# Packing fifteen constant loads into two and moving one weight load in an eight-core attention kernel

## What was changed

The fifteen constant tensors become two, one float32 and one bf16, laid out side by side by the host, with one transfer for each; the tiles of before become slices of the two. `load_w(1)`, the load of the second pair's weights, moves from the start of GpSimd's program to behind the square of the fourteenth tile's keys (KT is 16, so i == 13).

```diff
+WF = [8, 8, 1024, 8, 8, 128, 2, 1, 1, 1, 8]
+WB = [2, 160, 32, 128]
+CF, CB = sum(WF), sum(WB)
+def spans(widths):
+    return [(sum(widths[:i]), n) for i, n in enumerate(widths)]
...
+    cf_d = di("const_f", [128, CF])
+    cb_d = di("const_b", [128, CB], BF16)
...
+    cf = sbt(es, "cf", [128, CF], F32)
+    cb = sbt(es, "cb", [128, CB], BF16)
+    (bq_sb, bk_sb, bvb_sb, mur_sb, muk_sb, ident32_sb, selab_sb, onec_sb, maskprev_sb,
+     epsv_sb, xbT_f) = [cf[:, o:o + n] for o, n in spans(WF)]
+    csb_sb, sel_sb, ones32_sb, onesr_sb = [cb[:, o:o + n] for o, n in spans(WB)]
...
-    CONST_N = 15
+    CONST_N = 2
...
             load_x_f32(0)
-            for dst, src in ((bq_sb, bq_d), (bk_sb, bk_d), (bvb_sb, bvb_d),
-                             (mur_sb, mur_d), (muk_sb, muk_d), (ident32_sb, ident32_d),
-                             (selab_sb, selab_d), (onec_sb, onec_d),
-                             (maskprev_sb, maskprev_d), (epsv_sb, epsv_d),
-                             (csb_sb, csb_d), (sel_sb, sel_d), (ones32_sb, ones32_d),
-                             (onesr_sb, onesr_d), (xbT_f, xbT_d)):
-                sp.dma_start(out=dst[tuple([slice(None)] * len(src.shape))],
-                             in_=src).then_inc(c_in, 16)
+            sp.dma_start(out=cf[:, :], in_=cf_d).then_inc(c_in, 16)
+            sp.dma_start(out=cb[:, :], in_=cb_d).then_inc(c_in, 16)
...
             load_w(0)
-            load_w(1)
             for kind, i in plan.prolog:
                 if kind == "K":
                     k_square(i)
+                    if i == KT - 3:
+                        load_w(1)
```

More of the change, by code:

```diff
@@ L219, in build_program @@
     x_row_d = di("x_row", [1, D])
-    xbT_d = di("xbT", [128, NCC])
     wqkv_d = di("wqkv", [HP, 128, 3 * NCC * 128])
@@ L223, in build_program @@
     wv2t_d = di("wv2t", [128, NCC * D])
-    bq_d = di("bq_t", [128, HP]); bk_d = di("bk_t", [128, HP])
-    bvb_d = di("bvb", [128, D])
-    mur_d = di("mur_t", [128, NCC]); muk_d = di("muk_t", [128, NCC])
+    cf_d = di("const_f", [128, CF])
     cs_d = di("cs", [KT, 128, 1024], BF16)
[L228 to L236, removed]
+    cb_d = di("const_b", [128, CB], BF16)
     out_d = nc.dram_tensor("out", [OWN, D], F32, kind="ExternalOutput").ap()
@@ L256, in build_program @@
     xt = sbt(es, "xt", [128, NXB * 4096], BF16)
[L257 to L271, removed]
+    cf = sbt(es, "cf", [128, CF], F32)
[3 more added lines that the diff above has]
+    csb_sb, sel_sb, ones32_sb, onesr_sb = [cb[:, o:o + n] for o, n in spans(WB)]
+    sel_sb = sel_sb.rearrange("p (t m) -> p t m", t=5)
+    onesr_sb = onesr_sb[0:1, :]
     xbT_sb = sbt(es, "xbT_sb", [128, NCC], BF16)
@@ L1728, in make_in_maps @@
         "wrt": _by_chunk(W_r.T), "wk2t": _by_chunk(W_k2.T), "wv2t": _by_chunk(W_v2.T),
[L1729 to L1739, removed]
-    }
+    }
+    ones = np.ones((128, 1), np.float32)
+    half = [np.tile(bv[None, :], (128, 1)),
+            mu_r.reshape(NCC, 128).T, mu_k.reshape(NCC, 128).T,
+            np.eye(128, dtype=np.float32), selab, ones]
     in_maps = []
@@ L1755, in make_in_maps @@
         m["x_row"] = np.ascontiguousarray(row[None, :])
-        m["xbT"] = np.ascontiguousarray(row.reshape(NCC, 128).T)
         cs = np.empty((KT, 128, 2, 512), np.float32)
@@ L1761, in make_in_maps @@
         tb = max(t0 - 1, 0)
-        m["csb"] = np.stack([cos2[:, tb], sin2[:, tb]], 1).astype(BF)
-        m["maskprev"] = np.full((128, 1), 0.0 if qtr == 0 else 1.0, np.float32)
+        first = 0.0 if qtr == 0 else 1.0
+        m["const_f"] = np.concatenate(
+            [bq.reshape(HP, 128).T, bk.reshape(HP, 128).T] + half
+            + [first * ones, 1e-5 * ones, row.reshape(NCC, 128).T], 1).astype(np.float32)
+        m["const_b"] = np.concatenate(
+            [cos2[:, tb:tb + 1], sin2[:, tb:tb + 1], sel.reshape(128, 160),
+             np.ones((128, 160), np.float32)], 1).astype(BF)
         in_maps.append(m)
```

## What the kernel has to compute

```python
q = x @ Wq + bq; k = x @ Wk + bk; v = x @ Wv + bv          # split in 16 heads
q = q * cos + rotate_half(q) * sin; k = k * cos + rotate_half(k) * sin
ctx = softmax(q @ k.T / sqrt(64)) @ v
x = layernorm(x + ctx)
xp = shift_by_one(x)
xr = mu_r * x + (1 - mu_r) * xp; xk = mu_k * x + (1 - mu_k) * xp
x = layernorm(x + sigmoid(xr @ W_r.T) * (square(relu(xk @ W_k.T)) @ W_v.T))
```

## Baseline

| | us |
|---|---|
| device time, median of 3 (2503.57 to 2679.93) | 2506.08 |
| profiled execution, its time | 2504.59 |
| profiled execution, span of its slowest core | 2503.1 |
| spans of its eight cores | 2487.5 to 2503.1 |
| PE busy | 2288.1 (91%) |
| ACT busy | 2262.7 (90%) |
| DVE busy | 1056.9 (42%) |
| POOL busy | 274.7 (11%) |

### Profiler output for the unedited kernel

One profiled execution on the slowest core, in us unless ns is written; L12 is line 12 of the kernel. 1 busy time (PEld: TensorE's weight loads), 2 busy tenths in 40 slices (PEclk: granted clock), 3 DMA queues, 4 the chain that ended last, 5 costly groups with the idle time before them and its releaser, 6 DMA issues. The chain is left out here.

```text
span 2503.1 us, 74284 instructions; the slowest of 8 cores (2487.5 to 2503.1 us)
## 1 busy us (share of the span) xinstructions
PE 2288.1 (91%) x28696; PEld 1078.4 (43%) x28696; DVE 1056.9 (42%) x2244; ACT 2262.7 (90%) x2244; POOL 274.7 (11%) x279
## 2 busy tenths in 40 slices
PE   3679998999999999999999999999999987898987
PEld 2434444444444444444444444444444433333433
DVE  3544332533344333433353325333443312544785
ACT  3569999999999999999999999999999999998265
POOL 1111110100010000100010001000100000212330
PEclk9989999999999999999999999999999999999999
DMA  9987772132312321233223321322123142222302
GB/s 266 323 183 152 157 195 77 69 111 92 101 48 90 111 95 56 86 111 111 59 71 111 111 61 69 103 98 90 48 90 111 48 79 60 93 89 82 131 34 101
DMA packets 69108, 261.30 MB, mean 104 GB/s; under 512 B 7716, under 2 KB 24228, under 8 KB 49958
## 3 DMA queue, kind: packets, MB, share of 16 engines
q1 hardware_dynamic: 64886, 227.19, 26.5%
q0 software_dynamic: 3888, 29.36, 7.2%
HBM read 248.13 MB, written 37.75 MB: 114 GB/s over the span
## 5 line engine op out<-in xcount | busy, mean ns | idle before, releaser
L875 ACT ACTIVATE pt<-ps_s,mhat 128x1024 bf16<-128x1024 f32 x2048 | 2110.0, 1114 | 39.1 <-PE ps_s L784 31.6
L784 PE MATMUL ps_s<-a,kT 64*64 64x512 bf16 x8192 | 840.0, 396 | 97.1 <-ACT pt L875 87.5
L803 PE MATMUL ps_x<-pt,v_sb 64*64 64x512 bf16 x4096 | 619.3, 377 | 0.7 <-issue 0.7
L803 PE MATMUL ps_y<-pt,v_sb 64*64 64x512 bf16 x4096 | 614.1, 377 | 0.9 <-issue 0.9
L784 PEld LDWEIGHTS ps_s<-a,kT 64*64 64x64 bf16 x8192 | 263.7, 103 | 723.5 <-issue 687.3
L574 PE MATMUL ps_g<-xt,a 128*128 128x512 bf16 x1024 | 271.2, 391 | 59.2 <-ACT xt L855 49.2
L907 POOL TENSOR_TENSOR a<-kT 128x512 bf16<-128x512 bf16 x128 | 132.8, 1037 | 1545.9 <-DVE kT L988 1536.3
L586 PE MATMUL ps_g<-a,xt 128*128 128x128 bf16 x4096 | 272.1, 220 | 10.8 <-DVE a L1003 6.6
L803 PEld LDWEIGHTS ps_x<-pt,v_sb 64*64 64x64 bf16 x4096 | 232.4, 106 | 92.6 <-issue 2.7
L653 PE MATMUL ps_g<-pt,ones_sb 128*32 128x512 bf16 x4096 | 270.7, 384 | 1.7 <-DVE a L1195 1.7
L991 DVE TENSOR_SCALAR a<-ps_g,bk_sb 128x512 bf16<-128x512 f32 x128 | 96.0, 750 | 403.4 <-PE ps_g L574 403.4
(11 more groups left out here) (174 smaller groups left out, 1327.1 us busy)
## 6 DMA issues: line engine op xcount, KB each, us to landing
xt<-xT_spill SPq DMA_DIRECT2D x96, 1024.0 KB, 5.7
pt<-xT SPq DMA_DIRECT2D x16, 2048.0 KB, 15.1
a<-cs SPq DMA_DIRECT2D x128, 256.0 KB, 2.8
xt<-xT POOLq DMA_DIRECT2D x16, 1024.0 KB, 13.6
xT_spill<-xt SPq DMA_DIRECT2D x16, 1024.0 KB, 9.4
ctx_spill<-a SPq DMA_DIRECT2D x32, 256.0 KB, 2.4
a<-x_own SPq DMA_DIRECT2D x16, 512.0 KB, 4.4
a<-wqkv POOLq DMA_DIRECT2D x8, 768.0 KB, 11.0
```

The source lines that it names most:

```text
L784: r = pe.matmul(ps_s[n % 2][half * 64:half * 64 + 64, h * 512:(h + 1) * 512], kT[p % 2][h * 64:h * 64 + 64, c * 128 + half * 64:c * 128 + ...
L803: r = pe.matmul(acc[h * 64:h * 64 + 64, :], v_sb[p % 2][half * 64:half * 64 + 64, c * 128 + h * 64:c * 128 + h * 64 + 64], pt[half * 64:ha ...
L875: act.activation(pt[:, ppos(g) * 1024:(ppos(g) + 1) * 1024], ps_s[g % 2][:, :], AF.Exp, bias=mhat[:, g // WIN:g // WIN + 1], scale=0.125). ...
```

## A guess before measuring

The prediction took ScalarE's exponentials to set the pace from 159 us and transfers to bound the prologue. 11 us gained by the sixteenth cast, less 1 to 2 at the far end, gave 9.5 us: 2495.5 us, range 2489 to 2502.

## On the chip

Change in run time: -0.39%.

Over eight executions the kernel after took 2497.59 us (median), the kernel before beside it 2505.27 us. The ratio of the two is 0.9961, with a 95% interval of 0.9943 to 0.998: about 9.8 us less, somewhere between 5 and 14. The medians count every execution, also those in which the cores of one die ran slower (up to 2666.83 and 2717.06 us), and the ratios given here leave those out. So the change is small, but clear of noise.

The account below looks back on a forecast made before the run.

Parts of the forecast that it names:

- a gain ahead of the exponentials reaches the end almost one for one: From 159 us on, ScalarE's 2,048 exponentials keep the pace, so changed loading before them moves the end almost equally.
- the prologue is bound by transfers: Before the exponentials: DMA share 0.99 from 40 to 80 us, casts of x 7.2 us apart, each awaiting its 2 MB tile.
- that load 2.5 to 5 us: Moving the second pair's weights takes 0.75 MB written (1.5 MB read) out of the prologue, 2.5 to 5 us at 314 GB/s.
- the constants stood in the way of x's second load: In the head, x's second load issues at 22.31 us behind the constants; with the packs it should issue near 5 us.
- The sum up to the sixteenth cast: Start 2 us, first weights 5, packs 2, sixteen tiles at 7.2: sixteenth cast at 124 us instead of 135.40, 11 gained.
- unbroken stream: In the prologue, x tiles follow one another without gaps at 7.2 us each, after start, first weights and packs.
- The 1 to 2 us taken off at the far end: Moved weights issue near 121 us and share the DMA with the last tile; 1 to 2 us of the gain lost.
- The rival: Moved weights, ahead in GpSimd's queue, delay the last tile and first window's x by 6 us each: 2510 us; no chance given.

## Afterwards

### Why the prediction held, and where its sum was off

**The main cause.** The kernel became 9.8 us faster (ratio 0.9961, interval 0.9943 to 0.998; 7.0 us in the median core of the profiled execution), chiefly because the second pair's weight load left a stretch in which the DMA engines were full (share 1.00 from 3 to 20 us of core 1) for one in which they had room (0.74 from 120 to 160 us). With the move alone, the constants still in fifteen transfers, the first cast of x came at 21.40 us instead of 26.59 and that of the sixteenth and last tile at 130.94 instead of 135.16. With the two packs alone they came at 25.52 and 134.19, and the kernel's ratio to before was 0.9989 (0.9968 to 1.001). With both, but the weights loaded at the sixth tile, the first cast was early (20.09) and 4.7 of the 6.6 us were gone again by the sixteenth (133.24 against 128.54 us). The move is thus worth 4.2 to 5.7 us of the 6.6 at the sixteenth cast, the packs 1.0 to 2.4, by which of them is done first.

**That a gain ahead of the exponentials reaches the end almost one for one** was right. From the second exponential to the end of the last there are 2140.1 us before and 2139.2 after (from the medians of eight cores); the 6.4 us gained at the second exponential became 7.0 in the median core's span.

**That the prologue is bound by transfers** was right, and sharper than it was put: the head, which the prediction called slower than the rest, was for the most part as full. In the first 20 us of core 1 the DMA share was 0.89 before and 0.90 after, and from 3 to 20 us 1.00 in both, but the rate 182 and 241 GB/s. The stretch of the kernel before (length, busy of the five engines, PEclk, DMA share, GB/s):

```profile
0.00:20.00 20.00, 0.00 (x0) 0.00 (x0) 0.00 (x0) 0.00 (x0) 1.44 (x6) 1.00 0.89 182
...
```

The same stretch of the kernel after:

```profile
0.00:20.00 20.00, 0.00 (x0) 0.00 (x0) 0.35 (x5) 1.82 (x2) 0.91 (x5) 1.00 0.90 241
...
```

Equally busy engines moved a third more. The low rate went with the weight loads and not with the small packets: with the packs alone, 160 packets under 512 B left in the first 40 us of 1867, it still lasted until about 21 us (204 GB/s from 5 to 21 us, then 335), and with one pair's weights moved as well it was over by 16 us (336 GB/s from 16 to 22 us). Weights that are turned from float32 to bf16 on the way fill the engines at a low rate as written: one pair's 0.79 MB took 4.9 us of all sixteen, 160 GB/s. The prediction gave that load 2.5 to 5 us; it is worth the upper end, 5.2 us at the first cast, and 5.3 when it was put into the middle of the x tiles. Why it costs that much no run isolates; counted by what it reads in float32, twice the bytes, its rate would be 320 GB/s, like that of x. The Trainium skill says in "DMA: Bandwidth & Descriptors", section "Issuing engines are not separate DMA queues", that transfers from any engine run on the same 16 DMA engines and interleave. The traces agree: the weight load on GpSimd's queue, put among SyncE's x tiles, pushed the next two back by 2.7 and 2.6 us.

**That the constants stood in the way of x's second load** was the weak step of the reasoning. The prediction pointed to the late issue of that load, at 22.31 us behind the fifteen constants, as the reason for the slow head. With the packs alone that issue came at 3.18 us and the casts 1.0 to 1.1 us earlier. Thirteen transfers and some 1,700 packets under 512 B fewer are worth 1.1 us at the first cast while the engines also carry the second pair's weights, and 1.4 when they don't (21.40 to 19.99). The late issue cost more only where the engines ran out of work before it: with the move alone, on the four cores on which the DMA share fell to 0.43 to 0.52 between 17 and 19 us, the second cast came at 29.0 to 29.3 us, and on the other four at 26.2 to 27.2. At the sixteenth cast the two groups stand at 131.3 and 130.2 us, which is part of why the packs bring 2.4 us there once the weights are moved, and 1.0 while they are not. (Nor are all fifteen constants small: one is of 512 KB.) The same page of the Trainium skill, section "Measured (HBM→SBUF, 128 partitions, SWDGE, issued from GpSimd)", calls transfers under 64 KB dominated by their descriptors. Here thirteen of the fifteen constants are that small, and packing all of them brought these 1.0 to 2.4 us; no run separates the descriptors' share of it.

**The sum up to the sixteenth cast was too large.** It gave 124 us, 11 us gained; measured were 128.54 and 6.6. It made the x tiles an unbroken stream at 7.2 us each. On average that step held: 108.6 us from the first to the sixteenth cast in both kernels, 7.24 each. But the stream would have had its casts at 16.2, 23.4, 30.6, 66.6 and 124.2 us (first, second, third, eighth, sixteenth), and the medians of after are 19.99, 25.68, 32.73, 71.29 and 128.54. So about 2.2 of the 4.3 us are missing in the head, at the second and third cast, and the rest between the third and the eighth, where a step takes 7.7 us (7.6 before) and 7.2 from there on (7.1 before); the average of 7.2 hid this, as the first step is a short one.

The first cast is later than the stream by another 1.6 us, and no trace shows that this reached the sixteenth. The constants arrive late (the bf16 pack, issued at 1.97 us, lands at 19.07 on core 0), ScalarE's table load of 1.28 us follows, which the sum left out, and meanwhile the engines carry the next tiles, so that the second cast comes only 5.7 us after the first. The engines did not wait for it: their share on core 1 is 1.00 from 20 to 40 us. What makes the head 2.2 us dearer than the sum's terms, and the steps up to the eighth cast longer, no run isolates.

**The 1 to 2 us taken off at the far end were too much.** From the sixteenth cast to the second exponential there are 22.9 us before and 23.2 after, and from the eighth to the sixteenth cast 57.0 and 57.3: some 0.5 us in all. The moved load found its room, as the DMA share of 0.74 from 120 to 160 us had promised; the share is 0.82 after. The rival, that it would hold back the last tile and the first window's x by 6 us each and take the time to 2510 us, did not come true: the median wait of PE for that x was 5.2 us before and 5.4 after, over the eight cores. (Its 2510 us were not worked out either: 6 us each, one behind the other, are 12.)

So the time fell into the range by a mechanism that was right in the main, and by two errors that lean against each other: 4.4 us too much at the sixteenth cast, about 1 too much taken off behind it. That the sum lies so near the timed difference is in part luck. The 9.5 us of the sum compare with 7.0 in the profiled median core and 9.8 (5 to 14) in the timed ratio; these runs can't tell whether the sum or the landmarks lie nearer to the truth of the slowest core.

### What to carry to other kernels

Where the DMA share is near 1 from the first microseconds, the issue order matters little as long as the engines don't run out of work; count what each transfer takes of the engines, and move what isn't needed yet to a stretch whose share is lower. A load moved into another full stretch gains next to nothing: here 4.7 of its 5 us came back there. Price a load that converts its type by its own share of engine time in the DMA view, not by the bytes that it writes.

### What had not been expected of the hardware

An issue 19 us earlier, with the DMA engines full, moved the use of its data by 1 us (second load of x from 22.31 to 3.18 us, first cast from 26.59 to 25.52). A transfer of 80 KB issued at 1.97 us, behind one x tile and one pack, landed 17 us later. By then the engines had moved more than what was issued ahead of it: some 4.5 MB in the first 20 us of that core (225 GB/s), against 3.6 MB for the first tile, both packs and the weights. So loads issued later shared the engines with it; whether it would land earlier if they were held back was not tried. One microsecond went with whether the engines ran dry: with the move alone the second load of x issued at 16.5 to 16.8 us on four cores and at 17.4 to 17.8 on the other four, and the second cast came 2 to 3 us later on these. And the share of busy time alone hid the slow head: 0.89 before and 0.90 after in the first 20 us of core 1, at 182 and 241 GB/s.
